# The exponentials of an attention layer kept in SBUF instead of PSUM

## The chip, the core and the metric

The kernel runs on one core of a Trainium2 chip. The metric is the device time of one execution in microseconds (us). The engines are called as in the profile: PE (TensorE), DVE (VectorE), ACT (ScalarE), POOL (GpSimd) and SP (SyncE).

## The reference, cut to what matters

Four graph layers run one after the other over 3125 nodes of 256 features and 53125 edges sorted by destination. The change is in the third, a graph attention layer:

```python
e = leaky_relu(content_e * att_comb[:, 0] + pos_e * att_comb[:, 1], 0.2)   # edges x 4 heads
m = segment_max(e, dst)
ee = exp(e - m[dst])
a = ee / segment_sum(ee, dst)[dst]
ft = segment_sum(hc[src] * a[..., None], dst)      # 4 heads x 64 features
x = x + (ft + feat)
```

## The kernel before, in words

`attention_pass` gives each of the 128 partitions ("lanes") 416 consecutive edges, and walks along them. At step t every lane handles its t-th edge. The running sums (4 heads x 65 values: 64 features and the denominator) are kept in `state`, which lies in the space of the tile `aggT`, so the profile calls it `aggT`.

The 416 steps are cut into 28 batches: 25 of 16 steps, then 8, 4 and 4. The engines work so:

- **POOL** fetches one row of `att_table` for each lane and step, by an indirect DMA (L1757, "a fetch" below). Its row numbers are a column of `lane_source` in SBUF. There are 416 fetches, in order, into `att_rows`, a ring of 48 steps: a fetch of batch k waits only for the steps of batch k-3.
- **DVE** waits at the head of a batch for all its rows (L1842), computes the logits and the running and common maximum (L1842 to L1861), waits for ACT's exponentials, scales the carried state (L1902), copies the maxima into `state` (L1907), and then does the steps: every 4 rows are multiplied in place by their exponentials in one instruction of 128 x 1040 (L1869, "a weigh"), and every row is added to the state by one `scalar_tensor_tensor` of 128 x 260 (L1876, "a step", whose two tensor inputs, `state` or `att_carried` and `att_rows`, both lie in SBUF).
- **ACT** computes the exponentials of a batch, at most 68 per lane (L1778), in one of two PSUM tiles `ps_exps`.
- **SP** stores four steps of `state` at a time to the DRAM tensor `att_states` (L1746).

DVE's two readers of the exponentials before the change are the weigh and the scaling of the carried state:

```python
def exps(k):
    return ps_exps[k % 2][:, 0:H * (BATCHES[k][1] + 1)]
```

When all steps are done, lanes that share a node are joined, and POOL fetches the last state of every node (L1771). DVE divides by the denominators (L1956, in place on the fetched sums, with `att_inv` read by broadcast, both in SBUF) and adds to x (L1960). The layer after it has the same shape of loop: fetches at L2083, and at L2194 a step of 128 x 256 whose second tensor input, `best_ps_rows`, lies in PSUM. All stages follow each other.

Of the kernel before, what the change touches and what calls it, by code (L numbers as in the profile page):

```python
# [29 lines left out]
ALU = mybir.AluOpType  # L30
ACT = mybir.ActivationFunctionType

P_BITS = 7
P = 1 << P_BITS
# [7 lines left out]
TG = 4  # L42
# [17 lines left out]
H = 1 << H_BITS  # L60
# [16 lines left out]
BATCH = 16  # L77
CHUNK_BUFS = 3
HS = HD + 1
AS = H * HS + H  # L80
AR = AS + H
BATCHES = [(t, BATCH) for t in range(0, LANE - BATCH, BATCH)] + [(LANE - BATCH, 8), (LANE - 8, 4), (LANE - 4, 4)]
# [26 lines left out]
class Kernel:  # L109
# [28 lines left out]
    def sem(self, name):  # L138
        return self.ctx.enter_context(self.nc.semaphore(name))
# [1520 lines left out]
    def attention_pass(self):  # L1660
# [3 lines left out]
        nc, a = self.nc, self.a  # L1664
# [3 lines left out]
        lists_in, terms, exps_made, moved, cleared = (sem(f"att_{k}") for k in (  # L1668
            "lists_in", "logit_steps", "exps_made", "moved", "cleared"))
# [10 lines left out]
        def tiles_upto(k):  # L1680

            return sum(n for _, n in BATCHES[k % SLOTS:k + 1:SLOTS])

        def moves_upto(t, own=False):

            k = next(j for j, (t0, n) in enumerate(BATCHES) if t0 <= t < t0 + n)
            t0, n = BATCHES[k]
            i, j = t - t0, (t - t0) // TG
            groups = min(j + 1 + (i % TG >= HALF), n // TG)
            return 2 * (k + 1) + t0 // TG + groups + t + 1  # L1690

        with ExitStack() as ctx:
            rows = self.sb("att_rows", [P, ring, AR], ctx=ctx)
            lane_carry = self.sb("lane_carry", [P, LANE], ctx=ctx)
            batch_line = self.sb("batch_line", [P, sum(H * (n + 1) + 1 for _, n in BATCHES)], BF16, ctx)
            state = self.aggT[:].rearrange("p a n -> p (a n)")[:, 0:held * AS].rearrange("p (t d) -> p t d", d=AS)
            carried = self.sb("att_carried", [P, H * HS], ctx=ctx)
            line = self.h_lanes[:].rearrange("p b d -> p (b d)")[:, 0:LANE * H].rearrange("p (t h) -> p t h", h=H)
            node = self.sb("att_node", [P, AR], ctx=ctx)
            term = self.sb("att_term", [P, H, LANE], ctx=ctx)  # L1700
            logit, largest, common = (self.sb(f"att_{k}", [P, 2, H * (BATCH + 1)], ctx=ctx) for k in (
                "logit", "largest", "common"))
            none = self.sb("att_none", [P, AS], ctx=ctx)
            open_line = self.sb("att_open_line", [H, P], ctx=ctx)
            pick = self.sb("att_pick", [H, H, HS], ctx=ctx)
# [7 lines left out]
            whole = self.sb("att_whole", [P, AS], ctx=ctx)  # L1713
            inv = self.sb("att_inv", [NT, 2, fifth, H], ctx=ctx)
            neigh = self.aggT[:].rearrange("p a n -> p (a n)")[:, 0:NB * AS].rearrange("p (b d) -> p b d", d=AS)
            ps_exps = [self.ps(f"att_ps_exps{k}", [P, H * (BATCH + 1)], ctx) for k in range(2)]
            ps_upto = self.ps("att_ps_upto", [H, P], ctx)
            ps_before = self.ps("att_ps_before", [P, H], ctx)
            ps_share = self.ps("att_ps_share", [HS, 2, H, P], ctx)
# [3 lines left out]
            def heads(tile):  # L1723
                return tile.rearrange("p (h d) -> p h d", h=H)

            def flat(tile, k):

                return tile[:, k % 2, 0:H * (BATCHES[k][1] + 1)]

            def of_batch(tile, k):  # L1730
                return heads(flat(tile, k))

            def exps(k):
                return ps_exps[k % 2][:, 0:H * (BATCHES[k][1] + 1)]
            final, (t_final, n_final) = len(BATCHES) - 1, BATCHES[-1]
            end = state[:, (LANE - 1) % held, 0:H * HS]
            end_largest = of_batch(largest, final)[:, :, n_final]
            with nc.Block() as block:
                @block.sync
                def _(sp):  # L1740
                    sp.dma_start(line[:], self.term_line.rearrange("(p t) h -> p t h", t=LANE)).then_inc(lists_in, 16)
                    sp.wait_ge(cleared, 1)
                    sp.dma_start(states[P * LANE:P * LANE + P, :], none[:]).then_inc(spares_out, 16)
                    for t in range(0, LANE, TG):
                        sp.wait_ge(moved, moves_upto(t + TG - 1))
                        sp.dma_start(by_lane[:, t:t + TG, :], state[:, t % held:t % held + TG, :]  # L1746
                                     ).then_inc(states_out[t // BATCH % 2], 16)
# [26 lines left out]
                @block.scalar  # L1774
                def _(act):
                    for k, (t0, n) in enumerate(BATCHES):
                        act.wait_ge(terms, 6 * (k + 1))
                        nc.scalar.activation(exps(k), flat(logit, k), ACT.Exp).then_inc(exps_made, 1)  # L1778
                    act.wait_ge(shut, 4)
                    nc.scalar.activation(share[:], share[:], ACT.Exp).then_inc(shares, 1)  # L1780
                    act.wait_ge(spread, 1)
                    nc.scalar.copy(shares_all[:], ps_share[:]).then_inc(spread_kept, 1)
                    act.wait_ge(shut, 8)
                    nc.scalar.activation(before[:, 0:2, :], before[:, 0:2, :], ACT.Exp).then_inc(shares, 1)
# [24 lines left out]
                def _(dve):  # L1809
# [54 lines left out]
                    def weigh(k, j):  # L1864
                        t0, n = BATCHES[k]
                        t = t0 + j * TG
                        s, at = t % ring, t - t0 + 1
                        of = rows[:, s:s + TG, 0:H * HS].rearrange("p t (h d) -> p t h d", h=H)
                        nc.vector.tensor_tensor(  # L1869
                            of, of, heads(exps(k))[:, :, at:at + TG].rearrange("p h t -> p t h").unsqueeze(3)  # L1870
                            .to_broadcast([P, TG, H, HS]), ALU.mult).then_inc(moved, 1)

                    def step(t, starts):

                        dve.wait_ge(moved, moves_upto(t) - 1)
                        nc.vector.scalar_tensor_tensor(  # L1876
                            out=state[:, t % held, 0:H * HS],
                            in0=carried[:] if starts else state[:, (t - 1) % held, 0:H * HS],
                            scalar=lane_carry[:, t:t + 1], in1=rows[:, t % ring, 0:H * HS], op0=ALU.mult,
                            op1=ALU.add).then_inc(moved, 1)  # L1880

                    def close():

                        dve.wait_ge(ended, 1)
                        nc.vector.tensor_tensor_scan(upto[:, 1:P + 1], open_line[:], ps_upto[:], upto[:, 0:1], ALU.min,
                                                     ALU.max).then_inc(shut, 1)
                        dve.wait_ge(shut, 1)
                        nc.vector.tensor_tensor(share[:, 0, :], upto[:, 0:P], open_line[:], ALU.min).then_inc(shut, 1)
                        dve.wait_ge(shut, 2)
                        nc.vector.tensor_tensor(share[:, 0, :], share[:, 0, :], upto[:, 1:P + 1], ALU.subtract  # L1890
                                                ).then_inc(shut, 1)
                        nc.vector.tensor_tensor(share[:, 1, :], ps_upto[:], upto[:, 1:P + 1], ALU.subtract
                                                ).then_inc(shut, 1)

                    for k, (t0, n) in enumerate(BATCHES):
                        logits(k)
                        dve.wait_ge(exps_made, k + 1)
                        if k == 0:
                            nc.vector.memset(carried[:], 0.0).then_inc(moved, 1)
                        else:  # L1900
                            dve.wait_ge(moved, moves_upto(t0 - 1))
                            nc.vector.tensor_tensor(  # L1902
                                heads(carried[:]), heads(state[:, (t0 - 1) % held, 0:H * HS]),
                                heads(exps(k))[:, :, 0:1].to_broadcast([P, H, HS]), ALU.mult).then_inc(moved, 1)
                        if t0 >= held and t0 % BATCH == 0:
                            dve.wait_ge(*self.past(states_out[t0 // BATCH % 2], 16 * TG * (t0 // held)))
                        nc.vector.tensor_copy(  # L1907
                            state[:, t0 % held:t0 % held + n, H * HS:AS].rearrange("p t h -> p h t"),
                            of_batch(common, k)[:, :, 1:n + 1]).then_inc(moved, 1)
                        weigh(k, 0)  # L1910
                        if k == final:
                            close()
                        for t in range(t0, t0 + n):
                            step(t, t == t0)
                            if t % TG == HALF - 1 and t + HALF + 1 < t0 + n:
                                weigh(k, (t - t0) // TG + 1)
# [32 lines left out]
                    for q in range(5):  # L1949
                        some = slice(q * fifth, (q + 1) * fifth)  # L1950
                        of = neigh[0:NT, some, 0:H * HS].rearrange("p b (h d) -> p b h d", h=H)
# [317 lines left out]
```

## Time and profile before

| | |
|---|---|
| median of 3 runs | 2734.72 us (2733.89 to 2737.53) |
| the profiled execution, its own time | 2734.72 us |
| its span, first to last instruction | 2732.6 us |
| busy: PE, DVE, ACT, POOL | 50%, 58%, 25%, 51% of the span |
| fetches of the attention stage | 1476.2 to 2018.1 us after the start |

Busy shares are averages over four layers with different limits, so they don't say what bounds the stage of the change; the rows below are taken from that stage, at about 1476 to 2088 us. The span leaves out 2.1 us of the execution's time.

### The profile page before, as it was taken

What the parts mean: (1) busy time and instruction counts of PE and PEld (TensorE: products, weight loads), DVE (VectorE), ACT (ScalarE), POOL (GpSimd) and SP (SyncE); (2) the same over time, 40 slices, a digit from 0 to 9 for tenths busy, and PEclk for the clock granted to TensorE, in tenths of its full rate; (3) what the DMA queues carried; (4) which work ended last, traced back from release to release, by engine and by line L of the source; (5) the groups of instructions that cost most, each with busy time, mean ns of one, the idle gap of its engine ahead of it and who ended that gap; (6) DMA issues with size and microseconds to landing.
All of it is one profiled execution on the core that took longest, in us unless ns stands there. A gap on an engine that the chain in (4) does not pass through costs nothing. (4 is left out here: it accounts for less than half of the span.)

```text
span 2732.6 us, 26946 instructions
## 1 busy us (share of the span) xinstructions
PE 1354.9 (50%) x7570; PEld 1070.0 (39%) x7570; DVE 1588.9 (58%) x3262; ACT 672.6 (25%) x1528; POOL 1390.0 (51%) x1444
## 2 busy tenths in 40 slices
PE   3577877877669999997993000000002411111104
PEld 2466766776569999554553000000001300000003
DVE  2467777776769999731213776677675334433432
ACT  1112222221547777111111000000002233333331
POOL 2177777776300000301104777777744377777774
PEclk9889999999879999998997555555555655555557
DMA  2477777875065564101002666666642466666664
GB/s 79 118 236 237 233 233 235 238 228 151 1 181 153 154 154 117 42 2 17 13 12 63 201 216 218 201 208 214 211 161 65 139 213 208 209 212 207 211 212 134
DMA packets 272030, 433.06 MB, mean 158 GB/s; under 512 B 108749, under 2 KB 181031, under 8 KB 271883
## 3 DMA queue, kind: packets, MB, share of 16 engines
q1 hardware_dynamic: 202635, 247.61, 27.3%
q0 software_dynamic: 66784, 183.09, 24.9%
q8 instruction: 62, 1.02, 0.2%
q10 hardware_dynamic: 2464, 0.64, 0.1%
q14 instruction: 85, 0.70, 0.1%
HBM read 302.15 MB, written 128.80 MB: 158 GB/s over the span
## 5 line engine op out<-in xcount | busy, mean ns | idle before, releaser
L1757 POOL DMA_INDIRECT att_rows<-att_table,lane_source x416 | 416.4, 1001 | 126.7 <-issue 126.7
L2083 POOL DMA_INDIRECT best_rows<-message_source_table,lane_source x416 | 393.3, 946 | 167.5 <-issue 126.4
L735 POOL DMA_INDIRECT msg_rows<-message_source_table,msg_index x416 | 400.0, 962 | 147.8 <-issue 125.2
L2194 DVE SCALAR_TENSOR_TENSOR best_state<-best_state,lane_line,best_ps_rows 128x256 f32<-128x256 f32 x416 | 199.8, 480 | 316.2 <-ACT best_ps_rows L2108 297.9
L863 PE MATMUL msg_ps_sum<-msg_by_edge,msg_rows 128*128 128x128 f32 x1664 | 232.4, 299 | 109.3 <-DVE aggT L795 107.6
L1789 PE MATMUL att_ps_upto<-ident,att_largest 128*4 128x128 f32 x1 | 0.4, 375 | 564.1 <-DVE att_largest L1854 564.1
L863 PEld LDWEIGHTS msg_ps_sum<-msg_by_edge,msg_rows 128*128 128x128 f32 x1664 | 218.0, 210 | 140.3 <-issue 139.1
L2108 ACT ACTIVATE best_ps_rows<-best_rows,lane_weight 128x256 f32<-128x256 f32 x416 | 173.5, 462 | 359.2 <-DMA best_rows<-message_source_table,lane_source 359.2
L2142 PE MATMUL best_ps_self<-w_selfT,hT 128*125 128x256 f32 x100 | 51.7, 671 | 398.3 <-DVE x L2200 387.2
L847 PE MATMUL msg_ps_window<-msg_window,msg_by_node 128*128 128x256 f32 x832 | 209.0, 397 | 26.5 <-DMA msg_window<-message_window_table 21.4
L1789 PEld LDWEIGHTS att_ps_upto<-ident,att_largest 128*4 128x4 f32 x1 | 0.1, 83 | 564.8 <-DVE att_largest L1854 564.8
L818 ACT ACTIVATE msg_rows<-msg_rows 128x1024 f32<-128x1024 f32 x104 | 109.9, 1057 | 443.8 <-DVE msg_rows L760 443.8
L1089 PE MATMUL attr_ps_placed<-attr_ends,attr_by_edge 128*97 128x128 f32 x1664 | 201.0, 274 | 0.3 <-ACT aggT L998 0.3
L760 DVE TENSOR_TENSOR msg_rows<-msg_ps_window,msg_rows 128x1024 f32<-128x1024 f32 x104 | 126.9, 1220 | 127.4 <-DMA msg_rows<-message_source_table,msg_index 125.9
L1876 DVE SCALAR_TENSOR_TENSOR aggT<-aggT,lane_carry,att_rows 128x260 f32<-128x260 f32 x388 | 190.3, 491 | 13.6
L2142 PEld LDWEIGHTS best_ps_self<-w_selfT,hT 128*125 128x125 f32 x100 | 28.9, 320 | 420.7 <-DVE x L2200 403.8
L1089 PEld LDWEIGHTS attr_ps_placed<-attr_ends,attr_by_edge 128*97 128x97 f32 x1664 | 186.2, 165 | 0.5 <-issue 0.5
L795 DVE TENSOR_TENSOR aggT<-aggT,msg_ps_sum 128x256 f32 x416 | 172.0, 413 | 24.2 <-DVE aggT L795 20.7
L847 PEld LDWEIGHTS msg_ps_window<-msg_window,msg_by_node 128*128 128x128 f32 x832 | 160.3, 203 | 46.7 <-DVE msg_by_node L748 21.6
L1347 POOL MEMSET att_wc<- 128x512 f32 x1 | 0.5, 519 | 337.1 <-POOLq L907 337.1
L1366 POOL DMA_INDIRECT att_terms<-aggT,first_edge x25 | 29.5, 1178 | 275.5 <-ACT aggT L1533 195.1
L998 ACT COPY aggT<-attr_ps_placed 97x256 f32 x416 | 158.3, 380 | 42.1 <-ACT aggT L998 27.9
(290 smaller groups left out, 2711.9 us busy)
## 6 DMA issues: line engine op xcount, KB each, us to landing
att_states<-aggT SPq DMA_DIRECT2D x104, 528.0 KB
msg_window<-message_window_table SPq DMA_DIRECT2D x416, 128.0 KB
best_states<-best_state SPq DMA_DIRECT2D x104, 512.0 KB
attr_rows<-in_edge_attr SPq DMA_DIRECT2D x103, 192.0 KB, 3.3
msg_line<-place_line SPq DMA_DIRECT2D x52, 256.0 KB, 4.9
attr_line<-mask_line SPq DMA_DIRECT2D x52, 256.0 KB, 3.9
attr_carry<-carry_line SPq DMA_DIRECT2D x52, 256.0 KB
msg_rows<-message_source_table,msg_index POOLq DMA_INDIRECT x416
```

The source lines that it names most:

```text
L735: nc.gpsimd.indirect_dma_start(rows[:, s, t, :], None, table, bass.IndirectOffsetOnAxis(ap=index[:, s, t:t + 1], axis=0)).then_inc(self.ro ...
L760: nc.vector.tensor_tensor(rows[:, s, :, :], ps_window[s % 2][:], rows[:, s, :, :], ALU.add).then_inc(ev["added"], 1)
L795: nc.vector.tensor_tensor(at, at, ps_sum[s % 2][:, t, :, :], ALU.add).then_inc(tile_added[t], 1)
L847: last = nc.tensor.matmul(ps_window[s % 2][:, t, :], by_node[:, s % BUFS, t * P:(t + 1) * P], window[:, s % BUFS, t, k * window_width:(k + ...
L863: last = nc.tensor.matmul(ps_sum[s % 2][:, t, k, :], rows[:, s, t, k * P:(k + 1) * P], by_edge[:, s % BUFS, t, :], start=True, stop=True)
L998: nc.scalar.copy(outT[:, :, bass.ds(bases[t], P)], ps_placed[s % 2][:, t, :, :]).then_inc(stored[t], 1)
L1089: last = nc.tensor.matmul(ps_placed[s % 2][:, t, k, :], by_edge[:, s % BUFS, t, k * bw:(k + 1) * bw], ends[:, s % BUFS, t, :], start=True, ...
L1757: nc.gpsimd.indirect_dma_start(rows[:, t % ring, :], None, self.attention_table, bass.IndirectOffsetOnAxis(ap=self.lane_source[:, t:t + 1] ...
L1876: nc.vector.scalar_tensor_tensor(out=state[:, t % held, 0:H * HS], in0=carried[:] if starts else state[:, (t - 1) % held, 0:H * HS], scala ...
L2083: nc.gpsimd.indirect_dma_start(rows[:, g % SLOTS, t, :], None, table, bass.IndirectOffsetOnAxis(ap=self.lane_source[:, g * TG + t:g * TG + ...
L2108: last = nc.scalar.activation(weighed_row(n), rows[:, g % SLOTS, t, :], ACT.Copy, scale=self.lane_weight[:, n:n + 1])
L2194: nc.vector.scalar_tensor_tensor(out=state[:, g % STATE_BUFS, t, :], in0=before, scalar=self.lane_line[:, n:n + 1], in1=weighed_row(n), op ...
```

## The change

The exponentials get a tile in SBUF, `att_exps` of [128, 2, 68] float32, beside `logit`, `largest` and `common`; the two PSUM tiles go. ACT writes there, and the weigh and the scaling of the carried state read from there. Waits, order, shapes and counts are the same.

```diff
-            logit, largest, common = (self.sb(f"att_{k}", [P, 2, H * (BATCH + 1)], ctx=ctx) for k in (
-                "logit", "largest", "common"))
+            logit, largest, common, exps = (self.sb(f"att_{k}", [P, 2, H * (BATCH + 1)], ctx=ctx) for k in (
+                "logit", "largest", "common", "exps"))
...
-            ps_exps = [self.ps(f"att_ps_exps{k}", [P, H * (BATCH + 1)], ctx) for k in range(2)]
...
-
-            def exps(k):
-                return ps_exps[k % 2][:, 0:H * (BATCHES[k][1] + 1)]
...
-                        nc.scalar.activation(exps(k), flat(logit, k), ACT.Exp).then_inc(exps_made, 1)
+                        nc.scalar.activation(flat(exps, k), flat(logit, k), ACT.Exp).then_inc(exps_made, 1)
...
-                            of, of, heads(exps(k))[:, :, at:at + TG].rearrange("p h t -> p t h").unsqueeze(3)
+                            of, of, of_batch(exps, k)[:, :, at:at + TG].rearrange("p h t -> p t h").unsqueeze(3)
...
-                                heads(exps(k))[:, :, 0:1].to_broadcast([P, H, HS]), ALU.mult).then_inc(moved, 1)
+                                of_batch(exps, k)[:, :, 0:1].to_broadcast([P, H, HS]), ALU.mult).then_inc(moved, 1)
```

## Rows read from the trace of the kernel before

**Rows 1.** Busy us by engine, granted clock, DMA share, GB/s: 1480 to 2018

```profile
core 0: us, PE busy (x) PEld busy (x) DVE busy (x) ACT busy (x) POOL busy (x), PEclk, DMA share, GB/s
1480.00:2018.00 538.00, 0.00 (x0) 0.00 (x0) 366.67 (x714) 5.98 (x26) 412.01 (x414) 0.50 0.65 205
```

**Rows 2.** The waits of that stretch: engine, tile, line, releaser: us, times, longest

```profile
DVE att_logit L1842 <- DMA att_rows<-att_table,lane_source: 146.7, 25, 16.7
...
DVE att_carried L1902 <- ACT att_ps_exps L1778: 7.9, 27, 0.3
```

**Rows 3.** One group of the page: busy us, mean ns, idle before, releaser

```profile
L1757 POOL DMA_INDIRECT att_rows<-att_table,lane_source x416 | 416.4, 1001 | 126.7 <-issue 126.7
```

**Rows 4.** One batch in order of time: start us, us, engine, line, operation

```profile
1626.19 0.26 DVE L1842 TENSOR_TENSOR att_logit<-att_rows,att_term 128x64 f32<-128x64 f32 x1 [5.58 <-DMA att_rows<-att_table,lane_source]
...
1627.98 0.95 POOL L1757 DMA_INDIRECT att_rows<-att_table,lane_source  x1 [0.30 <-issue]
1628.06 0.42 DVE L1902 TENSOR_TENSOR att_carried<-aggT,att_ps_exps 128x260 f32<-128x260 f32 x1 [0.30 <-ACT att_ps_exps L1778]
...
1628.51 1.23 DVE L1869 TENSOR_TENSOR att_rows<-att_rows,att_ps_exps 128x1040 f32<-128x1040 f32 x1
1629.23 0.96 POOL L1757 DMA_INDIRECT att_rows<-att_table,lane_source  x1 [0.30 <-issue]
...
1630.49 1.11 POOL L1757 DMA_INDIRECT att_rows<-att_table,lane_source  x1 [0.30 <-issue]
1630.70 1.23 DVE L1869 TENSOR_TENSOR att_rows<-att_rows,att_ps_exps 128x1040 f32<-128x1040 f32 x1
...
1631.97 2.07 DVE L1876 SCALAR_TENSOR_TENSOR aggT<-aggT,lane_carry,att_rows 128x260 f32<-128x260 f32 x4
...
1633.15 1.17 POOL L1757 DMA_INDIRECT att_rows<-att_table,lane_source  x1 [0.30 <-issue]
1633.95 1.23 DVE L1869 TENSOR_TENSOR att_rows<-att_rows,att_ps_exps 128x1040 f32<-128x1040 f32 x1
...
1638.46 3.12 DVE L1876 SCALAR_TENSOR_TENSOR aggT<-aggT,lane_carry,att_rows 128x260 f32<-128x260 f32 x6
```

**Rows 5.** The same view: first instructions of the 25th and of the last batch

```profile
2000.30 0.26 DVE L1842 TENSOR_TENSOR att_logit<-att_rows,att_term 128x64 f32<-128x64 f32 x1 [5.25 <-DMA att_rows<-att_table,lane_source]
...
2029.28 0.17 DVE L1842 TENSOR_TENSOR att_logit<-att_rows,att_term 128x16 f32<-128x16 f32 x1
```

**Rows 6.** First fetches of a kind (start us, us), in order of time

```profile
1505.41 0.95 POOL L1757 DMA_INDIRECT att_rows<-att_table,lane_source  x1 [0.30 <-issue]
...
1506.66 1.07 POOL L1757 DMA_INDIRECT att_rows<-att_table,lane_source  x1 [0.30 <-issue]
```

**Rows 7.** Last fetches of those two kinds, in the same view

```profile
2015.49 1.08 POOL L1757 DMA_INDIRECT att_rows<-att_table,lane_source  x1 [0.30 <-issue]
...
2018.13 0.95 POOL L1757 DMA_INDIRECT att_rows<-att_table,lane_source  x1 [0.30 <-issue]
```

**Rows 8.** Fetches beside the division at the stage's end, in order of time

```profile
2055.54 1.49 DVE L1956 TENSOR_TENSOR aggT<-aggT,att_inv 125x1280 f32<-125x1280 f32 x1
2056.22 1.64 POOL L1771 DMA_INDIRECT aggT<-att_states,last_edge  x1 [0.30 <-issue]
...
2058.16 1.22 POOL L1771 DMA_INDIRECT aggT<-att_states,last_edge  x1 [0.30 <-issue]
```

**Rows 9.** Groups of the next layer, from the page: busy us, mean ns

```profile
L2083 POOL DMA_INDIRECT best_rows<-message_source_table,lane_source x416 | 393.3, 946 | 167.5 <-issue 126.4
...
L2194 DVE SCALAR_TENSOR_TENSOR best_state<-best_state,lane_line,best_ps_rows 128x256 f32<-128x256 f32 x416 | 199.8, 480 | 316.2 <-ACT best_ps_rows L2108 297.9
```

**Rows 10.** One line of VectorE: minimum, median, maximum ns

```profile
L1947 DVE TENSOR_TENSOR att_whole<-att_whole,att_first x1: 430/430/430, 2043.4 to 2043.4; 128x260 f32<-128x260 f32 x1
```

**Rows 11.** One line of ScalarE, output in SBUF

```profile
L1784 ACT ACTIVATE att_before<-att_before x1: 208/208/208, 2042.3 to 2042.3; 128x8 f32<-128x8 f32 x1
```

**Rows 12.** One line of ScalarE, output in PSUM

```profile
L1778 ACT ACTIVATE att_ps_exps<-att_logit x28: 190/231/231, 1502.4 to 2030.5; 128x68 f32<-128x68 f32 x25, 128x20 f32<-128x20 f32 x2, 128x36 f32<-128x36 f32 x1
```


## The prediction

> **What bounds the kernel now.** I read the page first, for the lines that the change touches, then the stage's own busy times, then its waits, then one batch in order of time. The stage of the change runs from about 1476 to 2088 us. In its loop POOL is busy 412 of 538 us and DVE 367 [rows 1]; neither is full, so busy shares don't name the bound. The waits do: DVE waits 146.7 us in 25 places for fetched rows [rows 2], and the fetches wait for nothing but their issue. A fetch undisturbed takes 0.95 us and the next starts 0.30 after its end [rows 4]; with the 946 ns that the same kind has in the next layer [rows 9], 16 of them take 16 x 1.246 = 19.94 us. The batches come every (2000.30 - 1626.19) / 18 = 20.78 us [rows 4, 5]. So POOL's issue sets the pace, DVE has 146.7 / 25 = 5.9 us to spare in each batch, and 20.78 - 19.94 = 0.84 us per batch is something that makes fetches longer; their mean is 1001 ns [rows 3].
>
> **What makes a fetch longer.** This is the row that decides. The fetch at 1633.15 takes 1.17 instead of 0.95: DVE is in a run of four steps from 1631.97, 0.525 apart and 0.49 long, and the third, begun at 1633.02, ends at 1633.51 [rows 4]. The fetch ends 0.81 us after that. The first and the last fetch of this kind are at 1506.66 and 2015.49, with 1.07 and 1.08 [rows 6, 7]; there are 110, they lose 0.18 us on average, and every fetch that meets a step in this way is longer. By contrast the fetch at 1629.23 lies in a weigh that began 0.72 before it and goes on for 0.51 after its start, and takes 0.96 [rows 4]; so do the first and the last in that position, at 1505.41 and 2018.13 [rows 6, 7], and all 78 of them (942 to 956 ns). A step has two tensor inputs in SBUF; a weigh has one in SBUF and one in PSUM. The next layer agrees: its steps have their second input in PSUM, and its 416 fetches have a mean of 946 [rows 9].
>
> That it is the place of the inputs and not the kind of instruction is seen at the end of the stage. The division L1956 is the weigh's own form (multiply in place, second input by broadcast) with both inputs in SBUF. The fetch at 2056.22 lies in the one that runs from 2055.54 to 2057.03, and takes 1.64; the next, at 2058.16, lies in the addition behind it and takes 1.22 [rows 8].
>
> From these rows one rule of arithmetic: a fetch that starts at S, while an instruction with two SBUF inputs is running that began over 0.13 us before S and ends at E, more than 0.13 after S, is longer by E - S - 0.13. It gives 1.63 for the fetch at 2056.22 and 1.18 for that at 1633.15. A new fetch then starts at E + 1.12. An instruction that began under 0.1 us before S doesn't hold the fetch.
>
> **The change, part by part.**
>
> *The weigh's length.* DVE's 260 elements took 0.42 with an input in PSUM [rows 4] and 430 ns with both in SBUF [rows 10]. 1280 elements took 1.49 [rows 8], so one element is 1.06 / 1020 = 1.04 ns and 1040 elements 1.49 - 240 x 1.04 ns = 1.24 us, against 1.23 now: 0.01 us more, 104 times, hidden in the 5.9 us per batch except in the last batches. Bounds: 0 to 0.03.
>
> VectorE: DVE Perf Modes (the Trainium skill, its section on the TRN2 errata) gives SBUF sources a fixed cost of 58 cycles and PSUM sources 120, at 0.96 GHz; by it a weigh would be shorter by 0.065 us, an estimate from that page, and the eight weighs of the last four batches would give back 0.5 us. The row of 430 ns beside 0.42 speaks against it.
>
> *ACT's exponentials.* The shortest in PSUM, 128x20, took 190 ns [rows 12]; 128x8 to SBUF took 208 [rows 11]. I take 0.03 us more per batch. DVE waits for it (7.9 us in 27 places [rows 2]), behind it are the carried state and all steps, but the 5.9 us cover it. Without that cover it would be 28 x 0.03 = 0.8 us.
>
> *The PSUM tiles that go* free no instruction and no wait. 0.
>
> *The weigh as an instruction with two SBUF inputs.* This is the term that counts, and it lies on POOL's path. I go through the batch of rows 4 again, with weighs of 1.24 and all of DVE 0.03 later. The weighs then run 1628.55 to 1629.79, 1630.75 to 1631.99 (two steps between), 1634.01 to 1635.25 and, as far on again, 1637.27 to 1638.51 (four between), and the steps after each begin 0.04 behind its end and 0.525 apart.
> - Fetch at 1629.23, in the first weigh: + 1629.79 - 1629.23 - 0.13 = 0.43. Next start 1629.79 + 1.12 = 1630.91.
> - 1630.91, second weigh, begun 0.16 before: + 0.95. Next 1633.11; the third step began 0.03 before it, so it is free, and the next starts at 1634.36.
> - 1634.36, third weigh: + 0.76. Next 1636.37, free by the same 0.03, then 1637.62.
> - 1637.62, fourth weigh: + 0.76. Next 1639.63, free, then 1640.88, in the fifth of six steps, which ends at 1641.14: + 0.13.
>
> Sum 3.03 us, against 0.84 on average now, and 0.98 in this very batch by the same arithmetic on the fetches at 1630.49, 1633.15 and three like them. The scaling of the carried state, which also gets two SBUF inputs, starts 0.11 after the fetch at 1627.98 and is over before the next, so it adds 0. The added waiting is 2.05 (like for like) to 2.2; I take 2.1.
>
> A batch of 16 rows then takes 22.9 us. DVE still waits at each head, 5.9 + 2.1 = 8 us, so POOL stays the bound. It counts for the rows of batches 2 to 25, that is 24 x 2.1 = 50 us. The 25th starts at 2000.30 and the last at 2029.28 [rows 5]: the three short ones wait for no rows, as the 25 waits say [rows 2]. Their 16 fetches end at 2019.1 now and would, counted from the same start, end about 2.2 later, 8 us ahead of the last batch: hidden. DVE's own additions there are 8 x 0.01 + 4 x 0.03 = 0.2.
>
> Before the first batch nothing changes, and all behind the loop moves as a block: POOL fetches its last states, then comes the next layer. Sum: 50 + 0.2 = 50 us. The profiled execution took 2734.72, its span 2732.6 and 2.1 around it; it is also the median of the runs shown. 2734.7 + 50 = 2785.
>
> **Bounds of the term.** It depends on where the fetches fall. If each weigh met them at random, one in (1.24 - 0.26) / 1.25 = 0.78 would be hit and lose half of 0.98: 4 x 0.38 = 1.5 per batch, with most of the 0.84 kept, so about + 1.3, or 31 us: 2766. If every weigh met a fetch as early as it can, 4 x 0.98 + 0.13 - 0.84 = 3.2 per batch, 77 us: 2812. My walk lies between, and it locks itself: a held fetch sends the next but one always into the next weigh 0.35 after its start. The second weigh is the weak place; were its margin of 0.16 against 0.13 missed, that fetch would be free, the next would lose 0.26 to a step and the third weigh would cost 0.22, so the batch would lose 1.80 instead of 3.03, some 0.9 more than now: 22 us, 2757.
>
> **Rivals.**
> - *The weigh holds nothing* (0.06). DVE hides 0.04 us per batch, the tail shows 0.2: 2735. For it: no row has this very instruction with SBUF inputs. Against it: L1956. SBUF — State Buffer (the Trainium skill, section on the two separate sides of SBUF) tells of DMAs issued by GpSimd that starve during an instruction of VectorE in a 2-port mode, an fp32 copy above all; by that sentence alone a multiply of two tensors would not hold them and the time would be this one. The same section also lets an instruction with two SBUF inputs hold GpSimd's instructions that read SBUF, for its whole length; by that one the time is my forecast. The steps and divisions do hold the fetches [rows 4, 8], so the trace agrees with the second.
> - *Faster* (0.03): the weigh holds a fetch only for an instant, but that is enough to place the following fetches between steps, where they are free. The 0.84 us that steps cost now would fall to the 0.13 of my walk: 24 x 0.7 = 17 us, 2718. It decides once the four weighs together cost under 0.7 per batch. Against it: the fetch of 1.64.
> - *The fetch loses again* (0.05): held to the end of a weigh, it is overtaken by the step that begins 0.04 later. Four times 0.525 more per batch, 50 us on top: 2835. The fetch at 2056.22 speaks against it, which got through between L1956 and L1960.
> - *Same mechanism, other phases* (0.11): the second weigh missed, 2757, or all met early, 2812.
>
> **How the numbers follow.** The walk as told has 0.75, with 2768 to 2803 as its own range. The rivals and the other phases share the rest. The range 2760 to 2810 reaches toward both bounds of the phases; outside it are the three rivals (0.14) and half of the other phases (0.06), together 0.20. A change of 0.2% is 5.5 us, about what a measurement tells from none. Faster by more 0.03, within it 0.06, slower 0.91.
>
> **What would show it.** Right: the 416 fetches of L1757 rise in mean from 1001 ns by 50 / 416 = 0.12 us to about 1120, with some 75 to 95 of them between 1.6 and 1.95; next layer's fetches stay at 946; DVE's waits at L1842 rise to about 195 us; L1869 is at 1.24, L1876 at 490. Wrong: fetches in a weigh at 0.95 (first rival), fetches over 2.1 us (third), or fewer DVE waits, which would make DVE the bound.

## The result and the profile after

| | before | after |
|---|---|---|
| median of 4 runs | 2734.30 us (2732.43 to 2737.53) | 2780.26 us (2778.51 to 2782.35) |
| ratio | 1 | 1.0167, 95% interval 1.0149 to 1.0184 |
| span of the profiled execution | 2732.6 us | 2772.6 us |

The change makes the kernel 46 us slower. The prediction was 2785 us, in a range of 2760 to 2810. The profiled execution after took 2774.67 us in all, less than the timed ones, so the difference of the spans (40.0) is smaller than that of the medians; the last paragraph of this section says in which stages.

The fetches and the next layer's fetches after, as the page groups them (busy us, mean ns, idle before), to hold against [rows 3, 9]:

```profile
L1753 POOL DMA_INDIRECT att_rows<-att_table,lane_source x416 | 463.2, 1113 | 126.7 <-issue 126.7
L2079 POOL DMA_INDIRECT best_rows<-message_source_table,lane_source x416 | 393.5, 946 | 167.2 <-issue 126.4
```

The fetches' mean rose from 1001 to 1113 ns, 416 x 0.112 = 47 us in all; the next layer's stayed at 946. Line numbers after the change are four lower than before. DVE's wait for rows in the stage, to hold against [rows 2] (engine, tile, line, releaser: us, times, longest):

```profile
DVE att_logit L1838 <- DMA att_rows<-att_table,lane_source: 189.0, 25, 16.7
```

It rose from 146.7 to 189.0 us: DVE is further from being the bound than before. Both sums hold a first wait of 16.7 us; without it a batch has 130.0 / 24 = 5.4 us of spare time before and 172.3 / 24 = 7.2 after. One batch in order of time, to hold against [rows 4]; the first row is the batch's 16th fetch:

```profile
1653.20 0.94 POOL L1753 DMA_INDIRECT att_rows<-att_table,lane_source  x1 [0.30 <-issue]
...
1655.99 0.26 DVE L1838 TENSOR_TENSOR att_logit<-att_rows,att_term 128x64 f32<-128x64 f32 x1 [7.14 <-DMA att_rows<-att_table,lane_source]
...
1657.89 0.43 DVE L1898 TENSOR_TENSOR att_carried<-aggT,att_exps 128x260 f32<-128x260 f32 x1 [0.33 <-ACT att_exps L1774]
...
1658.34 1.24 DVE L1865 TENSOR_TENSOR att_rows<-att_rows,att_exps 128x1040 f32<-128x1040 f32 x1
1659.44 0.96 POOL L1753 DMA_INDIRECT att_rows<-att_table,lane_source  x1 [0.30 <-issue]
...
1660.55 1.23 DVE L1865 TENSOR_TENSOR att_rows<-att_rows,att_exps 128x1040 f32<-128x1040 f32 x1
1660.71 1.89 POOL L1753 DMA_INDIRECT att_rows<-att_table,lane_source  x1 [0.31 <-issue]
...
1662.90 0.95 POOL L1753 DMA_INDIRECT att_rows<-att_table,lane_source  x1 [0.30 <-issue]
1663.80 1.23 DVE L1865 TENSOR_TENSOR att_rows<-att_rows,att_exps 128x1040 f32<-128x1040 f32 x1
1664.15 1.70 POOL L1753 DMA_INDIRECT att_rows<-att_table,lane_source  x1 [0.30 <-issue]
...
1667.06 1.23 DVE L1865 TENSOR_TENSOR att_rows<-att_rows,att_exps 128x1040 f32<-128x1040 f32 x1
1667.41 1.70 POOL L1753 DMA_INDIRECT att_rows<-att_table,lane_source  x1 [0.30 <-issue]
```

Look at the four weighs and at the fetches beside them. The weigh at 1660.55 ends at 1661.78; the fetch at 1660.71 lasts until 1662.60, 0.82 after that. The same holds at 1664.15 and 1667.41. Before, no fetch in a weigh was longer than 0.96. The first weigh is the exception: it runs from 1658.34 to 1659.58, and the fetch at 1659.44 begins so near to its end that it takes 0.96.

The weigh itself (minimum, median, maximum ns), against 1.23 us before [rows 4], and ACT's exponential, against [rows 12]:

```profile
L1865 DVE TENSOR_TENSOR att_rows<-att_rows,att_exps x104: 1226/1233/1237, 1499.2 to 2071.4; 128x1040 f32<-128x1040 f32 x104
```

```profile
L1774 ACT ACTIVATE att_exps<-att_logit x28: 218/259/260, 1498.6 to 2070.7; 128x68 f32<-128x68 f32 x25, 128x20 f32<-128x20 f32 x2, 128x36 f32<-128x36 f32 x1
```

And the stage as a window, against [rows 1]:

```profile
core 0: us, PE busy (x) PEld busy (x) DVE busy (x) ACT busy (x) POOL busy (x), PEclk, DMA share, GB/s
1480.00:2018.00 538.00, 0.00 (x0) 0.00 (x0) 333.14 (x647) 5.96 (x23) 421.63 (x383) 0.50 0.60 190
```

Where the 46 us are: in the profiled executions the fetches' loop, first to last start, went from 541.9 to 587.7 us, + 45.9. The first fetch began 3.8 us earlier (1472.5 instead of 1476.2), in stages that the change doesn't touch; from the last fetch to the stage's end 1.9 us were saved, as DVE had less left to do when it came; the rest of the kernel differs by 0.2. 45.9 - 3.8 - 1.9 - 0.2 = 40.0, the difference of the spans.

### The profile page after: what moved, and what is told of

It reads as the page before. It is cut to its first block and busy times, and to the rows that moved or that the text cites. A ratio compares the mean times of both kernels' runs of the same rounds, so it can differ in the third digit from the quotient of the medians.

```text
span 2772.6 us, 26946 instructions
## 1 busy us (share of the span) xinstructions
PE 1354.4 (49%) x7570; PEld 1068.0 (39%) x7570; DVE 1589.9 (57%) x3262; ACT 674.0 (24%) x1528; POOL 1436.7 (52%) x1444
## 5 line engine op out<-in xcount | busy, mean ns | idle before, releaser
L1753 POOL DMA_INDIRECT att_rows<-att_table,lane_source x416 | 463.2, 1113 | 126.7 <-issue 126.7
```

Source lines behind the costliest of these rows:

```text
L1753: nc.gpsimd.indirect_dma_start(rows[:, t % ring, :], None, self.attention_table, bass.IndirectOffsetOnAxis(ap=self.lane_source[:, t:t + 1] ...
```

## The experiments

Each is timed against the kernel before on the same chip; ratios are to that kernel.

**1. The weigh in two instructions.** In the changed kernel the weigh of four rows becomes two of two rows, with as many bytes read.

```diff
-                        of = rows[:, s:s + TG, 0:H * HS].rearrange("p t (h d) -> p t h d", h=H)
-                        nc.vector.tensor_tensor(of, of, <exponentials of 4 rows>, ALU.mult).then_inc(moved, 1)
+                        for half in range(2):
+                            of = rows[:, s + half * HALF:s + (half + 1) * HALF, 0:H * HS].rearrange(
+                                "p t (h d) -> p t h d", h=H)
+                            nc.vector.tensor_tensor(of, of, <exponentials of these 2>, ALU.mult).then_inc(moved, 1)
```

> The changed kernel with each weigh of 4 rows split in two instructions of 2 rows, back to back, exponentials still in SBUF. Theory (a fetch is held until the one instruction that is running ends): a piece is about 0.69 us long, so no fetch in a weigh can be longer than 0.95 + 0.69 - 0.26 = 1.4 us, against 1.70 to 1.89 in the changed kernel; by the walk with the fetches of the changed kernel the loss per batch falls from 2.6 to about 1.2 to 1.4 us, the mean of the 416 fetches to 1015 to 1035 ns, and the time to some 10 to 16 us above the kernel before: 2744 to 2751. Rival (the more bytes DVE reads from SBUF, the slower the fetches; bandwidth): the same bytes are read, so the mean stays at 1113 ns or above and the time at 2780. Rival (DVE's own time is what counts): 208 instructions instead of 104 make it slower than 2780.

Measured: 2746.22 us (2743.85 to 2751.39), ratio 1.0041 (1.0022 to 1.0059). The fetches, and one weigh in the order of time:

```profile
L1753 POOL DMA_INDIRECT att_rows<-att_table,lane_source x416 | 429.4, 1032 | 126.8 <-issue 126.8
```

```profile
1656.80 1.30 DVE L1868 TENSOR_TENSOR att_rows<-att_rows,att_exps 128x520 f32<-128x520 f32 x2
1656.96 1.36 POOL L1753 DMA_INDIRECT att_rows<-att_table,lane_source  x1 [0.30 <-issue]
```

Each piece takes 0.69 us (694 ns in the mean). The fetch at 1656.96 lies in a pair, of which the first piece ends at about 1657.49; it is longer by 0.41, not by what the pair's end at 1658.10 would give (1.01). So here a fetch gets in between two instructions, although the second piece has no wait ahead of it and begins 0.08 before the first ends; all 50 fetches that a first piece held ended 0.82 after that piece's end. The same bytes in shorter instructions cost 12 us instead of 46. Bandwidth as the cause is out; so is DVE's own time, which rose (208 x 0.694 = 144 us instead of 128). One fetch of a pair took 1.44 us, over the 1.4 that I had named: the piece that held it had begun only 0.08 before it. The scaling of the carried state does the same here:

```profile
1654.08 0.43 DVE L1900 TENSOR_TENSOR att_carried<-aggT,att_exps 128x260 f32<-128x260 f32 x1 [0.33 <-ACT att_exps L1774]
1654.16 1.17 POOL L1753 DMA_INDIRECT att_rows<-att_table,lane_source  x1 [0.30 <-issue]
1654.43 0.22 DVE L1905 COPY aggT<-att_common 128x64 f32<-128x64 f32 x1
1654.53 1.30 DVE L1868 TENSOR_TENSOR att_rows<-att_rows,att_exps 128x520 f32<-128x520 f32 x2
```

Seven fetches that began 72 to 84 ns after it were held like the one at 1654.16, while 23 that began 70 to 84 ns after a step took 0.95. So the margin of 0.1 us, under which an instruction was not to hold a fetch, isn't the same for all instructions.

**2. Only the carried state from SBUF.** The kernel before, with the exponentials computed twice.

```diff
+                        nc.scalar.activation(flat(kept_exps, k), flat(logit, k), ACT.Exp).then_inc(exps_made, 1)
                         nc.scalar.activation(exps(k), flat(logit, k), ACT.Exp).then_inc(exps_made, 1)
...
-                        dve.wait_ge(exps_made, k + 1)
+                        dve.wait_ge(exps_made, 2 * (k + 1))
...
-                                heads(exps(k))[:, :, 0:1].to_broadcast([P, H, HS]), ALU.mult).then_inc(moved, 1)
+                                of_batch(kept_exps, k)[:, :, 0:1].to_broadcast([P, H, HS]), ALU.mult).then_inc(moved, 1)
```

> The kernel before, but ACT computes the exponentials twice, into SBUF and then into PSUM, and only the scaling of the carried state (27 instructions of 0.43 us) reads SBUF; the weighs read PSUM as before. Theory: the second exponential delays DVE by about 0.25 us per batch, inside its spare 5.9 us; the carried state holds a fetch seldom and for less than 0.2 us, the fetches that steps hold change place a little: mean of the fetches 990 to 1005 ns, time within 5 us of before (2729 to 2739). Rival (the output of ACT in SBUF, or its longer latency, is what costs): 2750 or more.

Measured: 2726.64 us (2720.88 to 2732.89), ratio 0.9974 (0.9962 to 0.9987).

```profile
L1757 POOL DMA_INDIRECT att_rows<-att_table,lane_source x416 | 408.4, 982 | 126.7 <-issue 126.7
```

It isn't slower, so the carried state and ACT's output in SBUF are cleared. It is 8 us faster, outside what I expected, and the fetches' mean is 982 instead of the 990 to 1005 I named. Experiment 6 looks for the reason.

**3. Weighed rows in PSUM.** The kernel before, with exponentials in PSUM, and the weigh writes to PSUM, so that a step has only one input in SBUF, as in the next layer.

```diff
-            ps_exps = [self.ps(f"att_ps_exps{k}", [P, H * (BATCH + 1)], ctx) for k in range(2)]
...
+            ps_rows = self.ps("att_ps_rows", [P, TG, BANK], ctx)
+            ps_ends = ps_rows[0:HS, 2, 0:H * P].rearrange("p (h n) -> p h n", h=H)
+            ps_sums = ps_rows[:, 3, 0:H * HS].rearrange("p (h d) -> p h d", h=H)
...
-                return ps_exps[k % 2][:, 0:H * (BATCHES[k][1] + 1)]
+                return ps_rows[:, k % 2, AS:AS + H * (BATCHES[k][1] + 1)]
...
                         nc.vector.tensor_tensor(
-                            of, of, heads(exps(k))...
+                            ps_rows[:, :, 0:H * HS].rearrange("p t (h d) -> p t h d", h=H), of, heads(exps(k))...
...
-                            scalar=lane_carry[:, t:t + 1], in1=rows[:, t % ring, 0:H * HS], op0=ALU.mult,
+                            scalar=lane_carry[:, t:t + 1], in1=ps_rows[:, t % TG, 0:H * HS], op0=ALU.mult,
...
+                        if t > 0:
+                            dve.wait_ge(moved, moves_upto(t - 1))
...
-                            if t % TG == HALF - 1 and t + HALF + 1 < t0 + n:
+                            if t % TG == TG - 1 and t + 1 < t0 + n:
```

> The kernel before with exponentials in PSUM, and the weigh writes its product into PSUM (4 banks, one row in each) instead of in place; a step then has one input in SBUF and one in PSUM. The weigh of the next 4 rows comes after the fourth step instead of after the second. No instruction of the steps has two SBUF inputs. Theory: no fetch beside weighs and steps is longer than 0.96 us, the mean falls from 1001 to about 950 ns, a batch takes 19.95 to 20.05 us instead of 20.8, and the loop is 19 to 21 us shorter: 2713 to 2716 us. Rival (steps hold fetches for another reason than their two inputs in SBUF): the mean stays about 1000 and the time within 3 us of 2734. Rival (DVE becomes the bound through the moved weigh): DVE's waits for rows vanish.

Measured: 2717.14 us (2714.80 to 2719.04), ratio 0.9937 (0.9915 to 0.9958); in a second set of runs 2719.26, 0.9942 (0.9928 to 0.9957).

> The kernel with weighed rows and exponentials in PSUM, a second time, to stand beside the next one on the same chip: 2714 to 2719 us, mean of the loop's fetches 949 to 956 ns.

```profile
L1757 POOL DMA_INDIRECT att_rows<-att_table,lane_source x416 | 397.4, 955 | 126.8 <-issue 126.8
```

```profile
1628.19 1.25 DVE L1871 TENSOR_TENSOR att_ps_rows<-att_rows,att_ps_rows 128x1040 f32<-128x1040 f32 x1
1629.16 0.95 POOL L1757 DMA_INDIRECT att_rows<-att_table,lane_source  x1 [0.31 <-issue]
1629.47 2.05 DVE L1878 SCALAR_TENSOR_TENSOR aggT<-aggT,lane_carry,att_ps_rows 128x260 f32<-128x260 f32 x4
1630.42 0.95 POOL L1757 DMA_INDIRECT att_rows<-att_table,lane_source  x1 [0.30 <-issue]
```

The fetch at 1629.16 meets the weigh's end, the one at 1630.42 lies inside the run of steps, and both take 0.95. Of 416 fetches only two, at the stage's start beside other work of DVE, are above 1 us, and the loop is 18.9 us shorter (523.0 instead of 541.9). A batch got 20.81 - 20.10 = 0.71 us shorter, so of the 0.84 that the prediction ascribed to steps 0.71 are shown to be theirs. Of the rest, 16 x 0.003 = 0.05 is that an undisturbed fetch took 949 instead of 946 ns here, and 0.06 is that undisturbed fetches start 1.25 us apart in the rows, 16 of them 20.00 and not 19.94. The time is a little over my 2713 to 2716, with a batch of 20.10 us where I had 19.95 to 20.05.

**4. The same with exponentials in SBUF.** One line of difference to experiment 3: `of_batch(exps, k)` of the changed kernel in place of the PSUM tile. Now only the weighs and the scaling of the carried state have two SBUF inputs.

> The same as the one before with weighed rows in PSUM, but the exponentials in SBUF as in the changed kernel: weighs have two SBUF inputs, steps don't. Theory: of the four weighs of a batch about three hold a fetch, for 0.85 us each, nothing else does: 2.6 us per batch, mean about 1105 ns, the time 2775 to 2783 us, thus as the changed kernel and about 65 us above the one with exponentials in PSUM. Rival (it is the steps that cost more in the changed kernel): 2716 to 2734.

Measured: 2778.96 us (2776.43 to 2781.15), ratio 1.0165 (1.0143 to 1.0187).

```profile
L1754 POOL DMA_INDIRECT att_rows<-att_table,lane_source x416 | 462.5, 1112 | 126.7 <-issue 126.7
```

3 and 4 differ in where the exponentials lie and in nothing else, and by 62 us. Three of the four weighs of a batch hold a fetch, by 0.86 to 0.87 us each; 74 fetches of the loop took 1.8 to 1.9 us, such as this one:

```profile
1662.43 1.25 DVE L1868 TENSOR_TENSOR att_ps_rows<-att_rows,att_exps 128x1040 f32<-128x1040 f32 x1
1662.67 1.82 POOL L1754 DMA_INDIRECT att_rows<-att_table,lane_source  x1 [0.30 <-issue]
```

**5. Later weighs in the changed kernel.** Two memsets on idle tiles in front of the wait for the exponentials.

```diff
+                        dve.wait_ge(spent, 2 * k)
+                        for tile in (ends, whole):
+                            nc.vector.memset(tile[:], 0.0).then_inc(spent, 1)
                         dve.wait_ge(exps_made, k + 1)
```

> The changed kernel with two memsets on tiles not in use (65x512 and 128x264) in front of DVE's wait for the exponentials, about 0.45 us more of DVE's time per batch; nothing that is read is changed. In the changed kernel the first weigh of a batch meets a fetch 1.10 us after its own start, just too late to hold it. Theory (the loss is set by where fetches fall in weighs): with the weigh 0.45 later the fetch falls at about 0.65 and is held for about 0.45, the second, third and fourth weigh hold as before; a batch takes 23.0 to 23.1 us instead of 22.64, the mean of the fetches is 1135 to 1145 ns, and the time 5 to 11 us above the changed kernel: 2785 to 2791. Rival (DVE's 5.9 to 8 us per batch hide any such addition, and the loss doesn't depend on the place): 2780, as the changed kernel.

Measured: 2819.95 us (2816.24 to 2822.08), ratio 1.0306 (1.0292 to 1.0321). That is 40 us above the changed kernel, where I expected 5 to 11: the direction was right, the size wrong by four times.

```profile
L1754 POOL DMA_INDIRECT att_rows<-att_table,lane_source x416 | 503.5, 1210 | 126.8 <-issue 126.8
```

```profile
1670.18 0.48 DVE L1896 MEMSET att_ends<- 65x512 f32 x1
1670.67 0.28 DVE L1896 MEMSET att_whole<- 128x264 f32 x1
1670.73 2.57 POOL L1754 DMA_INDIRECT att_rows<-att_table,lane_source  x1 [0.30 <-issue]
1670.87 0.36 DVE L1902 TENSOR_TENSOR att_carried<-aggT,att_exps 128x260 f32<-128x260 f32 x1
1671.15 0.21 DVE L1907 COPY aggT<-att_common 128x64 f32<-128x64 f32 x1
1671.25 1.23 DVE L1866 TENSOR_TENSOR att_rows<-att_rows,att_exps 128x1040 f32<-128x1040 f32 x1
1672.51 0.49 DVE L1873 SCALAR_TENSOR_TENSOR aggT<-att_carried,lane_carry,att_rows 128x260 f32<-128x260 f32 x1
```

The fetch at 1670.73 takes 2.57 us. Everything that can hold it begins later: the carried state at 1670.87, the weigh at 1671.25. By my rule it should be free. It ends at 1673.30, 0.82 after the weigh's end. That is of the kind of the third rival of the prediction ("the fetch loses again"), here in 25 fetches of the loop, one per batch. What differs from the changed kernel is that carried state, copy and weigh now stand behind memsets and follow each other without a wait that is still open: from the second memset on each begins before the one ahead of it has ended, and the weigh begins 0.02 after the carried state's end.

**6. Later weighs in the kernel before.** One memset of 128x590 at the same place.

```diff
+                        nc.vector.memset(spent[:], 0.0)
                         dve.wait_ge(exps_made, k + 1)
```

> The kernel before (exponentials in PSUM) with one memset of 128x590 on a tile not in use in front of DVE's wait for the exponentials, about 0.25 us more of DVE's time per batch. The kernel with only the carried state in SBUF was 8 us faster than before, though it did more. Theory (its gain comes from DVE's delay alone, which moves the steps against the fetches so that fewer fetches meet a step): this one gains the same, 2724 to 2730 us, with a fetch mean of 980 to 988 ns. Rival (the gain came from the carried state reading SBUF): 2734, mean 1001.

Measured: 2729.61 us (2725.59 to 2739.25), ratio 0.9978 (0.9969 to 0.9988).

```profile
L1759 POOL DMA_INDIRECT att_rows<-att_table,lane_source x416 | 412.8, 992 | 126.8 <-issue 126.8
```

More work on DVE makes the kernel 5 us faster, as in experiment 2: DVE has time to spare in each batch, and the steps now stand otherwise against the fetches, so fewer meet: 87 are above 1 us instead of 108, and 62 in experiment 2. The first weigh comes later in its batch by 0.18 us here and by 0.16 in experiment 2. The mean of 992 is above the 980 to 988 I expected. The profiled execution (2739.25) is the slowest of its eleven, but by what lies ahead of the loop, which starts at 1480.5 instead of 1476.2; the loop itself is 3.6 us shorter than before, that of experiment 2 8.0. So a delay without any SBUF input of the carried state gives a gain, and is the likely cause of most of the 8 us; why experiment 2 gains more with the same delay isn't settled.

**7 and 8. What the long hold needs.** Experiment 5 with one wait added: behind the memsets (7), or in front of the first weigh (8).

```diff
+                        dve.wait_ge(spent, 2 * (k + 1))
                         dve.wait_ge(exps_made, k + 1)
```

> The changed kernel with the two memsets, and a wait for their end in front of the scaling of the carried state. Without that wait the run took 2820 instead of 2785 to 2791: one fetch per batch, which starts beside the memsets, was held for 1.6 us through carried state, copy and first weigh, though all three begin after it. Theory A (instructions that follow one another without a wait form a train, whose place before the fetch is taken when they are handed to DVE, not when they begin): with the wait the train begins later, that fetch is free again, and the rule of the walk holds: mean of the fetches 1130 to 1150 ns, no fetch over 1.95 us, 2783 to 2795 us. Theory B (the memsets hold the fetch): as without the wait, 2815 to 2825, mean about 1210.

```diff
+                        dve.wait_ge(moved, moves_upto(t0) - 2)
                         weigh(k, 0)
```

> The changed kernel with the two memsets, no wait behind them, but one in front of the first weigh of a batch for the copy of the maxima before it. Theory A (train): the train ends with the copy, so the fetch beside the memsets is held only to the end of the carried state, about 0.4 us instead of 1.6, and the next one meets the first weigh for about 0.3: 3.0 to 3.4 us per batch, no fetch over 1.95 us, 2786 to 2800 us. Theory B (the memsets hold it): 2815 to 2825.

Measured: 2789.93 us for 7 (2787.96 to 2791.85), ratio 1.0204 (1.0187 to 1.0221), and 2792.18 for 8 (2790.74 to 2794.44), ratio 1.0218 (1.0200 to 1.0235). Experiment 7's fetches, and the same place in it:

```profile
L1754 POOL DMA_INDIRECT att_rows<-att_table,lane_source x416 | 476.4, 1145 | 126.7 <-issue 126.7
```

```profile
1662.78 0.28 DVE L1896 MEMSET att_whole<- 128x264 f32 x1
1662.85 0.95 POOL L1754 DMA_INDIRECT att_rows<-att_table,lane_source  x1 [0.30 <-issue]
1663.09 0.43 DVE L1903 TENSOR_TENSOR att_carried<-aggT,att_exps 128x260 f32<-128x260 f32 x1
1663.44 0.41 DVE L1908 COPY aggT<-att_common 128x64 f32<-128x64 f32 x1
1663.54 1.23 DVE L1866 TENSOR_TENSOR att_rows<-att_rows,att_exps 128x1040 f32<-128x1040 f32 x1
1664.10 1.49 POOL L1754 DMA_INDIRECT att_rows<-att_table,lane_source  x1 [0.30 <-issue]
```

And in 8:

```profile
1662.02 1.29 POOL L1754 DMA_INDIRECT att_rows<-att_table,lane_source  x1 [0.30 <-issue]
1662.14 0.36 DVE L1902 TENSOR_TENSOR att_carried<-aggT,att_exps 128x260 f32<-128x260 f32 x1
1662.42 0.21 DVE L1907 COPY aggT<-att_common 128x64 f32<-128x64 f32 x1
1662.66 1.24 DVE L1866 TENSOR_TENSOR att_rows<-att_rows,att_exps 128x1040 f32<-128x1040 f32 x1
1663.62 1.11 POOL L1754 DMA_INDIRECT att_rows<-att_table,lane_source  x1 [0.30 <-issue]
```

In 7 the fetch beside the memsets (1662.85) is free, and the next, 0.56 after the first weigh's start, is held by it for 0.54, as the prediction's rule says. In 8 the fetch at 1662.02 is held, by a carried state that begins 0.12 after it, but only to that one's end (1662.50), and gets in before the weigh. The memsets are the same in 5, 7 and 8, so they don't hold the fetch. An instruction that stands in line behind another without an open wait can thus take its place before a fetch although it begins after it, and in experiment 5 the fetch waited for all that stood there. It doesn't always wait for all: in experiment 1 carried state, copy and first piece stand in line just so, the piece 0.02 behind the carried state, and all 21 fetches that the carried state held got in ahead of the piece (0.82 after the carried state's end). There the fetch began after the instruction that held it, in 5 before any of them. Which of this decides isn't shown. That it is the handing over to DVE that counts is how I read it; no row shows that moment.

**9. The division too.** Experiment 3, with inverses and product of the last division in PSUM.

```diff
-                        nc.vector.reciprocal(inv[:, q % 2, :, :], of[:, :, :, HD]).then_inc(divided, 1)
+                        nc.vector.reciprocal(over, of[:, :, :, HD]).then_inc(divided, 1)      # over, part: in ps_rows
...
-                        nc.vector.tensor_tensor(of[:, :, :, 0:HD], of[:, :, :, 0:HD],
+                        nc.vector.tensor_tensor(part, of[:, :, :, 0:HD],
...
-                        nc.vector.tensor_tensor(to, to, of[:, :, :, 0:HD], ALU.add).then_inc(divided, 1)
+                        nc.vector.tensor_tensor(to, to, part, ALU.add).then_inc(divided, 1)
```

> As the one before, and the division at the stage's end as well: the inverses and the product go to PSUM, so neither the product nor the addition to x has two SBUF inputs. Theory: the eight fetches of the last states that are held for 0.28 to 0.76 us (4.0 us in sum) are free, and the stage ends up to 4 us earlier: 2 to 4 us under the one before, 2711 to 2715. Rival (DVE's chain of division, addition and statistics sets the end of the stage, not the fetches): no difference.

Measured: 2712.60 us (2710.51 to 2715.73), ratio 0.9916 (0.9902 to 0.9930); experiment 3 beside it 2719.26.

```profile
2040.32 1.50 DVE L1962 TENSOR_TENSOR att_ps_rows<-aggT,att_ps_rows 125x1280 f32<-125x1280 f32 x1
2040.98 0.95 POOL L1771 DMA_INDIRECT aggT<-att_states,last_edge  x1 [0.31 <-issue]
```

The fetch beside the division takes 0.95 instead of 1.64 [rows 8]. The 25 fetches of last states are busy for 23.7 us instead of 27.7, 4.0 less, as expected; the medians differ by 6.7, and the runs of the two kernels lie 5 and 8 us apart among themselves, so the rest isn't assigned. In the profiled executions the way from the loop's last fetch to the next layer's first is 3.6 us shorter (130.8 instead of 134.4). This is the fastest of all: 22 us under the kernel before and 68 under the changed one's median.

## Why the prediction was right, and where it was off

- **The bound and the mechanism** were as told: DVE's waits rose, POOL's fetches got longer beside weighs with two SBUF inputs, 78 of them to between 1.6 and 1.95 us (75 to 95 were foretold), and experiments 2, 3 and 4 show that this and nothing else of the change costs the time. The rival "the weigh holds nothing", the one for "faster" and the one for phases missed or met early are out. SBUF — State Buffer (the Trainium skill, section on the two separate sides of SBUF) says that the pair of ports that VectorE and GpSimd share is an exclusive lock, held for a whole instruction; the trace agrees for a fetch that begins inside such an instruction, 1.36 us in a piece of 0.69 (experiment 1) and 1.89 in a weigh of 1.23.
- **The term for one batch was mis-sized**: 2.1 us foretold; measured 22.64 - 20.81 = 1.83 from the heads of batches 1 to 25, and 24 x 1.83 = 44 instead of 50. In the walk the step that failed is the first one, "Fetch at 1629.23, in the first weigh: + 0.43". The others came out as walked: + 0.95, + 0.76, + 0.76, + 0.13 foretold, 0.95, 0.76, 0.76, 0.13 in most batches. The first cost nothing, for the fetch stood 1.10 us behind that weigh's start and not 0.68. I had taken DVE's place in time from the batch before the change, later by 0.03. But a batch begins when its last row has landed, and this came 2.83 us after the 16th fetch's start in the mean, instead of 3.10 (2.79 in the batch shown). While the fetches are spread out the DMA engines are less busy, 0.60 instead of 0.65; that this is why rows land sooner was not tried. That the sum came out within 5 us is in part luck: a batch lost 22.64 - 20.00 = 2.64 us instead of 3.03, but it had also lost less before, 20.81 - 20.00 = 0.81, where the walk with its 2.1 takes 3.03 - 2.1 = 0.93.
- **Two readings behind it** were off without harm to the sum: the 5.9 us of spare time per batch took in the first wait of 16.7 us (5.4 without it), and the 0.84 was 0.71 by experiment 3. The margin of the rule (over 0.13 us holds, under 0.1 doesn't) held in the loop of the changed kernel, but not in experiment 1.
- **The small terms.** The weigh grew from 1230 to 1233 ns; I had said 10 more. By the table of the Trainium skill (VectorE: DVE Perf Modes, section on the TRN2 errata) an SBUF source saves 62 cycles against a PSUM source, 0.065 us by the estimate in the prediction; the trace doesn't agree, the difference is 3 ns the other way. ACT's exponential grew from 231 to 259 ns, 0.03 us as estimated.
- **The tail** was hidden as told: the last fetch started 19.8 us after the 25th batch's head instead of 17.8, and DVE's last step came 2 us nearer to it.
- **A rival too lightly dismissed**: "the fetch loses again" had 0.05, with the fetch of 2056.22 against it. In this change it doesn't occur, but one more instruction in the line brings it about, for 1.6 us per batch (experiment 5).

## What to carry to other kernels

Where GpSimd issues indirect DMAs and its issue is the bound, look for VectorE instructions with both tensor inputs in SBUF: here each form of them (step, weigh, division, scaling) could hold an issue until its end. Moving one input to PSUM, as in experiments 3 and 9, removed it, and moving one from PSUM to SBUF brought it in. Four weighs of 1.23 us in a batch cost 46 us, eight of 0.69 cost 12. Such a loss is read off issue by issue against VectorE's rows, not from busy shares, and its size hangs on tenths of a microsecond of phase: a walk through one batch gave it to 13% for this change (2.1 for 1.83), and missed it fourfold in experiment 5.

## What the runs showed of the hardware that was not expected

- A line of instructions without an open wait between them held a fetch that began before any of the holding ones: 1.62 us in experiment 5, where the rule of single instructions gives 0; with a wait in the line 0 or 0.34 (experiments 7 and 8). A fetch that had begun after the holding instruction waited for that one alone, with others in line behind it (experiment 1).
- A first weigh 0.16 to 0.18 us later in its batch, on an engine with 5.4 us to spare, went with a kernel 5 to 8 us faster (experiments 2 and 6), and one 0.34 to 0.53 later with a changed kernel 10 to 40 us slower (experiments 5, 7 and 8; the shortest delay, in 5, cost the most).
- A weigh that writes PSUM took 1.25 us (experiments 3 and 4), one that writes SBUF 1.23: the output's place counted for 0.02, the second input's for 0.003 to 0.004.
